# Replacing the strings that order four lanes on each engine

**Profile.** How to read it: one execution, slowest core, us unless ns; L and a number is a source line. 1 busy time by engine, 2 the same in 40 slices (tenths; PEclk the granted TensorE clock), 3 DMA queues, 4 the chain that set the end, 5 groups by cost and what they waited for, 6 DMA issues and landing times.

```text
span 534.7 us, 11752 instructions; the slowest of 8 cores (532.3 to 534.7 us)
## 1 busy us (share of the span) xinstructions
PE 493.9 (92%) x4138; PEld 411.5 (77%) x4138; DVE 431.4 (81%) x1591; ACT 368.2 (69%) x1086; POOL 178.4 (33%) x211
## 2 busy tenths in 40 slices
PE   2989999999899999988999999999999997868997
PEld 1978879988687889756888778996798976647765
DVE  5798743789897889998899687789976999799653
ACT  3399973429559527999538985579756249875994
POOL 1720060563424432511575013182452640065000
PEclk9999999999999999999999999999999999899999
DMA  8940000000000020001000011000000000000001
GB/s 215 307 143 1 2 1 2 1 2 2 5 18 1 1 61 1 2 6 36 21 2 1 2 61 41 1 2 1 2 1 1 1 2 1 2 1 1 1 21 60
DMA packets 10657, 13.83 MB, mean 26 GB/s; under 512 B 992, under 2 KB 9312, under 8 KB 10592
## 3 DMA queue, kind: packets, MB, share of 16 engines
q1 hardware_dynamic: 10592, 13.03, 8.3%
HBM read 10.93 MB, written 2.10 MB: 24 GB/s over the span
## 4 chain that ended last, share of the span: by engine, by line
PE 54%; ACT 19%; DVE 15%; POOL 6%; issue 3%; DMA 3%; SPq 0%; DVEq 0%; POOLq 0%; ACTq 0%
PE bank L517 44%; ACT pr L480 10%; PE bank L616 6%; ACT pT L487 5%; PE bank L558 2%; DVE pr L842 2%; POOL mask L369 1%; POOL hrs L408 1%; DMA pT<-wqkv 1%; PE bank L640 1%; POOL small L362 1%; DVE pr L910 1%; DVE z L803 1%; DVE pT L862 1%; DVE hst L987 1%
## 5 line engine op out<-in xcount | busy, mean ns | idle before, releaser
L480 ACT ACTIVATE pr<-pr,nmax 128x256 f32<-128x256 f32 x320 | 159.7, 510 | 5.5 <-DVE nmax L842 3.2
L842 DVE CUSTOM_DVE_ANT_0 pr<-bank,mask 128x256 f32<-128x256 f32 x256 | 93.6, 419 | 21.3 <-PE bank L517 20.9
L487 ACT ACTIVATE pT<-bank 128x512 f32<-128x512 f32 x160 | 91.8, 596 | 22.6 <-PE bank L616 22.3
L616 PE MATMUL bank<-ident,pr 128*128 128x128 f32 x640 | 93.1, 277 | 9.0 <-DVE nmax L842 5.4
L616 PEld LDWEIGHTS bank<-ident,pr 128*128 128x128 f32 x640 | 71.5, 141 | 23.2 <-issue 10.5
L360 POOL TENSOR_SCALAR small<-mv 128x2 f32<-128x2 f32 x48 | 12.1, 253 | 230.3 <-DVE mv L785 230.2
L480 ACT ACTIVATION_READ_ACCUMULATOR pr<-pr,nmax 128x1 f32 x320 | 64.8, 203 | 0.0
L517 PE MATMUL bank<-qk 32*128 32x256 f32 x768 | 58.2, 293 | 5.3 <-DVE qk L834 1.6
L517 PEld LDWEIGHTS bank<-qk 32*128 32x128 f32 x768 | 47.2, 183 | 18.0 <-DVE ctxT L929 4.3
L517 PE MATMUL bank<-w_s,pr 128*128 128x256 f32 x256 | 59.5, 380 | 0.0
L517 PE MATMUL bank<-pT,vp 128*32 128x256 f32 (+1 forms) x640 | 50.1, 385 | 3.8 <-ACT pT L487 3.8
(11 more groups left out here) (147 smaller groups left out, 1112.0 us busy)
## 6 DMA issues: line engine op xcount, KB each, us to landing
x<-x SPq DMA_DIRECT2D x8, 256.0 KB, 3.8
adji<-adj SPq DMA_DIRECT2D x8, 256.0 KB, 6.2
out<-x SPq DMA_DIRECT2D x8, 256.0 KB, 2.2
pT<-w SPq DMA_DIRECT2D x1, 1024.0 KB, 12.6
w_s<-w SPq DMA_DIRECT2D x1, 1024.0 KB, 11.3
pT<-wqkv SPq DMA_DIRECT2D x1, 768.0 KB, 7.3
rows_s<-rows SPq DMA_DIRECT2D x1, 768.0 KB, 10.2
pr<-wqkv SPq DMA_DIRECT2D x1, 768.0 KB, 11.9
```

What stands on the lines that cost most here:

```text
L480: nc.scalar.activation(pr[l][:, h % GROUP, t, :], pr[l][:, h % GROUP, t, :], ACT.Exp, scale=-1.0, bias=nmax[l][:, h, t:t + 1], accum_out=r ...
L487: nc.scalar.activation(pT[l][:, h % GROUP], b[h % 2][:], ACT.Copy).then_inc(sem(l, s, "pT_ready"), 1)
L616: m = nc.tensor.transpose(b[h % 2][:, j, t * P:(t + 1) * P], pr[l][:, h % GROUP, t, j * P:(j + 1) * P], ident[:])
L842: V.tensor_tensor_reduce(pr[l][:, h % GROUP, t, :], b[h % 2][:, t, :], mask[l][:, t, :], -QSCALE, HUGE, ALU.add, ALU.min, nmax[l][:, h, t: ...
```

**Starting point.**

| | before |
|---|---|
| median of the runs | 536.46 us |
| the profiled execution's own time | 536.53 us |
| its span (slowest core) | 534.7 us |
| spans of the eight cores | 532.3 to 534.7 us |
| TensorE (PE) busy | 493.9 us (92%) |
| VectorE (DVE) busy | 431.4 us (81%) |
| ScalarE (ACT) busy | 368.2 us (69%) |
| GpSimd (POOL) busy | 178.4 us (33%) |
| granted TensorE clock, mean of each core | 0.994 to 0.997 |

**Task.**

```python
h = jnp.maximum(_layernorm(x), 0.0); x = x + L0(h, adj)   # A and B: 8-head attention over allowed pairs, then feed-forward, two layernorms
h = jnp.maximum(_layernorm(x), 0.0); x = x + L1(h, adj)   # B: mean of messages of the neighbours, plus an update product
h = jnp.maximum(_layernorm(x), 0.0); x = x + L2(h, adj)   # C: 4-head graph attention, weights from edge types
h = jnp.maximum(_layernorm(x), 0.0); x = x + L3(h, adj)   # D: 8-head attention with the mask adj > 0

# the core of L0 (L3 has the same shape):
scores = jnp.einsum('bhqd,bhkd->bhqk', q * scale, k)
scores = jnp.where(allowed[:, None], scores, -jnp.inf)
attn = jax.nn.softmax(scores, axis=-1)
ctx = jnp.einsum('bhqk,bhkd->bhqd', attn, v)
```

**Change tried.** The strings of all five engines are replaced. Each new string has as many characters for each lane as the old one, so every engine issues the same instructions on the same data, with each lane's own steps in the same order; only the interleaving of the lanes differs. On SyncE the steps of stage A issue nothing, and the lanes of its stage D steps come in the same order in both strings: 1, 2, 3, 0, then 2, 1, 3, 0.

```diff
--- before.py
+++ after.py
@@ -92,25 +92,25 @@
 LANE_STEPS = [(s, *step) for s in STEPS for step in STEPS[s]]
 
 ORDER = {
-    "sync": ("3112203012032130"),
-    "gpsimd": ("001112212003113221111021301122223221111300320200223331103023133121333301000122111211322022230223003121113320033323222330"
-        "0030003310300300"),
-    "scalar": ("000010110011101002001122022333111312213110300113220110112221132312220022000021222202112313223122311101312131320033211111"
-        "111111103133302233213221122112222312121112312211112123311112110122022131122113202132213022121210211010322111223112032030"
-        "201111031133331333333030222301200001122021033333222032130330302323333210230200231320330332202302022001200010010331301223"
-        "223111300112101131010003233321130300030331323000003023331330022300020103323232022222222321201030102332223232330222200323"
-        "32332323230132300301222230030000202000010201331133310013010130333300133030013310110001100333310033000030"),
-    "tensor": ("000011010110100210013221123220313113021132101012311202313122012200320120202120211212111212222212111103221013101321323230"
-        "112203111131032323320231201110132131212313121211210213133113113120222021032110211321231023210312210210321310221123132231"
-        "121011130313323232312201010020132133311231201303030232303122330103233120320322103301232002021002010310301320212222330222"
-        "100310030213032312032023031103301303002302303233020301002130333330232312322202003010330323002232323230232002022033120320"
-        "02020321233300212200000231133310130030330130130310133010301133001031030103030030"),
-    "vector": ("000000110211110201001010311231122002320331122133223112213031323201203112122111002212122211102111202121201111103112222102"
-        "313212011131120231122230221111231321210312221322113113321120031110001011232322132210321322333021231221021102131001301223"
-        "011321103320323121013000132013012333213303132121032212313232332103203010123231300220313011313101013032203010333021222001"
-        "313103101210023231021320221232011310123013301120220222030233003203102203033222003203231010023121310213310321330322032023"
-        "022233003333023232011223323233000233000223223023203330032230003200113020320200021003030303231030303001103303303030100303"
-        "101310303301200010331030"),
+    "sync": ("1023122130210330"),
+    "gpsimd": ("001022110123112322113101131222221021113000200312222333103033113121333001011122110231332202022302032121113310333032223230"
+        "0000300333002003"),
+    "scalar": ("000111010001101000201122323231121123011100311002323111120112223310222022000012202212213231232321211012313313112030211111"
+        "111111103133230233123221121212222312121113221211112132301111121120232201311222112211232222011211010133022111122102332030"
+        "201111331133310333330332223022030100102201313330220323203302330231333102320212002033330332023202022001102000010313301222"
+        "311312100131013200101102133023330300013330331000200323313323002300200103332322211220222222200032313232203232330222200232"
+        "32323332323013300301222320030002002000010201133313301101301300333300133003013031100010110333313003000030"),
+    "tensor": ("000010110110100210013232112232013113211031201210121301230123212200320120021212022121112112322212110112223131310123102230"
+        "123210111131230320332321201110132213112313121201121231313113113120222021310210211212332123012321010123021310321122132213"
+        "121011133130323322312020120010131213331321201320303032303213032103203213203132203312032002012010200130301320122232320220"
+        "203100130213023320310320320113300310302302330233020302100113033333022332322202010030330332002232323230232020021203223030"
+        "02020321333020122020001023133310130030330130130130133010103031301013030103030030"),
+    "vector": ("000000112011120101001010311231122302232311102332211122303030312321320112121112012022212001211213121231210111113212221212"
+        "012012101131123211222030211132211310212312223211210311321100320011011321132321202213212333032321231220121102113001202133"
+        "113210130302332101132000312011302333233113320123122012231323133212300133102003320323020111301131013032003212003332120210"
+        "310313101200123123201201203331211110322320131200220222300203302303012203032322003203310120123021312130130323233012022033"
+        "232103323332230200320233232233000310302203223023203330202330002301230010320200010203030310323030330100310303013330000300"
+        "133110033301000131203030"),
 }
 
 
```

**Outcome.** Run time stayed within half a per cent, down by 0.31%.

With the new strings the kernel takes 534.93 us (median of 11 runs) against 536.58 us before (11 runs on the same chip): 1.65 us less, a ratio of 0.9969 with a 95% interval of 0.9957 to 0.9981. The profiled execution took 534.82 us.

A forecast was written before the change was run, and what follows sets the result against it. TensorE was taken to bound the kernel: 493.9 us of matmul work stay, and of its 41.1 us of waits 12.8 + 12.6 = 25.4 can move. Taking back about 2 gives 536.5 - 2 = 534.5 us, range 527.5 to 541.5.

The forecast's parts named there:

- The 2 us: Between 27 and 508 us: the new interleaving takes back about 2 us of the 25.4 us of TensorE's waits within reach.
- the stretch: Little to be had up to 440 us; from 440 to 508 us 12.6 us of TensorE's waits, behind small VectorE and GpSimd steps.
- The 12.8 us of waits: TensorE's waits from 27 to 440 us, counted with 12.6 us up to 508 us as the 25.4 us another interleaving can move.
- What the strings cannot reach: TensorE's waits in the first 27 us (10.8 us, loading sets the pace) and last 27 us (4.9 us, few lanes left).
- The risk: Late steps ahead of ready ones on in-order engines: waits between 27 and 508 us grow some 5 us; slower by over 0.2%: 0.36.

**Why the prediction was right, and where it was wrong.**

- **The size and the direction held, the size in part by luck.** The forecast was that the new interleaving takes back about 2 us of TensorE's waits, 534.5 us. Measured: 534.93 us, 1.65 us less than before. The 2 us were an estimate without a wait named for them, the stretch was wrong, and the time shows only about half of what the cores gained (both below).
- **The main cause:** in the first third of the strings ready work of other lanes covers waits of TensorE, small steps that it waits for come sooner, and the gain is carried to the end. With the new strings up to 185 us and the old ones behind, the kernel took 0.9967 of the time before (0.9953 to 0.998), the whole of the measured gain (0.9969). From 26 to 187 us the same matmuls then took 1.06 us less, and TensorE's waits in them fell from 5.10 to 3.89 us (medians of the eight cores; from 36 us on the granted clock was 1.00 on all of them in both kernels). The next three steps of TensorE, in unchanged order, took 3.58 us where they had taken 4.58 to 4.61: GpSimd no longer makes two masks, 3.95 us, ahead of the statistics that the rows wait for. The lead, that is how much earlier the same matmuls end than before, stood at 1.7 us at 212 us and at 1.8 at the end.
- **The place was wrong.** The step of the prediction was that little is to be had up to 440 us, where TensorE is busy for 400.2 of 413 us, and that the small steps of VectorE and GpSimd behind 440 us hold the rest. New strings from 324 us on alone gave 1.0011 (1.0001 to 1.002), no gain. The 12.8 us of waits in the dense 413 us were few beside the work, but a lead won there lasted, while behind 440 us the lead of the full change rose to 4.2 us and fell back to 2.3 within 20 us. From 445 us to the end TensorE's waits did not shrink: 12.96 us before, 13.30 with all strings new (medians of the cores, for the same matmuls).
- **What the strings cannot reach was right.** The lead is 0.0 us at 26 us, and the first wait for normalised rows stays (6.5 us before, 6.8 after).
- **The risk was real and about as large as stated.** The forecast gave 5 us for a late step in front of ready ones. With GpSimd's string left old and everything else new, the kernel took 4.48 us more than before (541.62 against 537.14 us); with GpSimd's alone new, 4.43 us more (541.07 against 536.64). Part of this came in a way that was not foreseen: VectorE's instructions beside GpSimd's whole-tile steps were stretched, two of them from 0.88 to 2.98 us, and TensorE waited for what stood behind them. Another part was the clock: with GpSimd's alone new, four steps of TensorE that had taken 4.8 us took 7.7 on two cores, and 9.1 to 10.3 on the six whose clock fell behind the wait. Six characters of TensorE's string alone cost 0.22%: two waits of 0.54 and 0.58 us went, and one of 1.38 us came, since VectorE's order had not moved with it. The strings are one schedule: neither GpSimd's part, nor the rest without it, nor these six places are a gain by themselves.
- **Not foreseen: part of the cores' gain does not reach the time.** Cores whose mean granted clock was 0.997 fell from 533.7 us (median of six, one profiled run) to 530.7 us (median of 31, 11 runs), 3.0 us against the 1.65 us of the time, which goes by the slowest core. In ten of the eleven runs that core's mean granted clock was 0.993 or less. New strings up to 324 us gave no shorter time than in the first third alone (0.9973 against 0.9967), and no shorter cores at the same clock: 530.3 against 530.6 us at 1.000, 532.5 against 532.4 at 0.997.

Open: which other exchanges before 187 us win what is kept of the 1.06 us there, and whether the new order between 185 and 324 us itself calls forth the lower clock. One profiled execution of each kernel speaks for it: between 190 and 250 us the clock fell on two of eight cores with all strings new and on three with the new ones up to 324 us, and on four with all new but GpSimd's; it fell on none of the 40 cores of the five kernels with TensorE's old string there. No run isolated it.

**What to carry to other kernels.**

Interleaving strings of in-order engines are one schedule: judge them together, and compare the ends of equal sets of work on the bounding engine, since that shows where a lead is won, kept or lost, here to 0.1 us at most places and to 0.5 us across a stretch that varied from core to core. In the stretch where the bounding engine is densest a lead of 1.7 us was kept to the end; in the slack stretch behind it one of 4.2 us fell back to 2.3. A median over cores compares two kernels only among cores of the same clock. An engine busy for a third of the span can still set the end, by when it runs beside another.

**What the runs showed of the hardware.**

**VectorE beside GpSimd.** A VectorE instruction that runs while GpSimd works on a whole tile of 128x512 can take two to four times as long. With GpSimd's string alone new, one of 0.69 us took 1.67 us, from 413.20 to 414.87 us, beside a GpSimd step that ended at 414.32 (412.97 + 1.35); two of 0.73 us together took 2.61 us and ended at 417.40 us, beside GpSimd steps that ended at 417.25 (415.95 + 1.30). Not every instruction is stretched: with GpSimd's string alone left old, two statistics instructions that ran from 169.06 us on beside a GpSimd step of 1.44 us took 0.74 us together, as in the kernel before with GpSimd idle (190.11 us). Summed over the run, VectorE is busy for 435.5 us with GpSimd's string alone left old, and for 432.2 us with all strings new. The Trainium skill, page "SBUF — State Buffer", section "Who interferes with whom", says that a VectorE instruction with two inputs in SBUF contends with a GpSimd instruction that reads SBUF, and that the order of issue decides which of the two is held up. The rows agree in part: the instruction of 1.67 us was issued 0.23 us behind GpSimd's and done 0.55 us after its end, a little less than its own 0.69 us.

**The clock falls in the dense stretch too.** Core 1 of the kernel after, from 192 to 205 us, and then core 7:

```profile
192.00:198.00 6.00, 4.74 (x43) 4.24 (x42) 5.48 (x18) 1.90 (x4) 2.02 (x4) 1.00 0.31 87
198.00:205.00 7.00, 7.00 (x42) 6.42 (x42) 5.21 (x21) 4.08 (x12) 0.00 (x0) 0.51 0.00 0
```

```profile
192.00:198.00 6.00, 5.23 (x48) 4.72 (x47) 5.91 (x20) 1.90 (x4) 2.22 (x5) 1.00 0.31 83
198.00:205.00 7.00, 6.98 (x66) 6.44 (x65) 6.79 (x27) 5.13 (x16) 0.00 (x0) 1.00 0.00 0
```

Core 1 had worked 4.74 of 6 us, with one wait of 1.20 us in it, then ran at 0.51, the level of 1.2 GHz, and issued 42 matmuls where core 7 at 2.4 GHz issued 66. It ended at 533.0 us, core 7 at 530.1, though core 7 fell as well, from 240 us on (0.60 from 240 to 244 us); so what such a stretch costs at the end is not read from these two cores alone. In the profile of the kernel before no core falls between 192 and 250 us; most of its low stretches lie behind 450 us.
